# Second attention of a fused four-layer kernel: a row operation and three scalar operations take other places in their engines' order

### Which function is being tuned?

```python
q = _rms_norm((draft_hidden @ Wq.T).reshape(bsz, draft_len, H, HD), q_norm_w).transpose(0, 2, 1, 3)
kv_in = jnp.concatenate([context_hidden, draft_hidden], axis=1)
k = _rms_norm((kv_in @ Wk.T).reshape(bsz, total_len, KVH, HD), k_norm_w).transpose(0, 2, 1, 3)
v = (kv_in @ Wv.T).reshape(bsz, total_len, KVH, HD).transpose(0, 2, 1, 3)
q, k = _rope(q, draft_position_ids), _rope(k, full_position_ids)
scores = jnp.einsum('bhqd,bhkd->bhqk', q, jnp.repeat(k, N_REP, axis=1)) * SCALE
attn = jnp.einsum('bhqk,bhkd->bhqd', jax.nn.softmax(scores, axis=-1), jnp.repeat(v, N_REP, axis=1))
x = x + attn.transpose(0, 2, 1, 3).reshape(bsz, draft_len, H * HD) @ Wo.T
```

### What does the change do?

On DVE, the row operation on `O_BANK` moves from the end of the step to a place ahead of the maximum of the scores, and the second pair of low probability halves moves ahead of the rotation of k and the low half of v. On ACT, the high half of v moves ahead of the logarithm, and the exponential that makes the root (`r`) moves behind the first of the four score exponentials.

```diff
@@ scalar
+        def exponential(u, h):
+            last = eng.activation(s_banks(u)[:, h, :], s_banks(u)[:, h, :], ACT.Exp, bias=bias[:, u % 2, h:h + 1],
+                                  scale=r_q(u)[:, h:h + 1], accum_out=total[:, u % 2, h:h + 1])
+            if h == SHARE - 1:
+                last.then_inc(S["exps"], 1)
...
                 last.then_inc(S["ss_k"], 1)
+                wait(eng, S["attn"], u - 7)
+                eng.activation(v[:, u % 8, 0, :, :], kv_view[:, :, 1, :], ACT.Copy).then_inc(S["v_hi"], 1)
                 eng.wait_ge(S["ss_q"], u + 1)
                 eng.wait_ge(S["ss_k"], u + 1)
                 wait(eng, S["r"], 2 * u)
                 eng.activation(log_ms[:, :], sums[:, u % 2, :], ACT.Ln, scale=1.0 / HEAD_DIM, bias=eps[:, 1:2])\
                    .then_inc(S["r"], 1)
-                wait(eng, S["attn"], u - 7)
-                eng.activation(v[:, u % 8, 0, :, :], kv_view[:, :, 1, :], ACT.Copy).then_inc(S["v_hi"], 1)
-                eng.wait_ge(S["r"], 2 * u + 1)
-                wait(eng, S["bias"], u - 7)
-                wait(eng, S["k_cs"], u - 7)
-                eng.activation(r[:, u % 8, :], log_ms[:, :], ACT.Exp, scale=-0.5).then_inc(S["r"], 1)
...
-            u = unit(s, SCORE)
+            score = unit(s, SCORE)
+            if score is not None:
+                eng.wait_ge(S["bias"], score + 1)
+                wait(eng, S["share"], 2 * (score - 1))
+                exponential(score, 0)
+            u = unit(s, PROJ)
             if u is not None:
-                eng.wait_ge(S["bias"], u + 1)
-                wait(eng, S["share"], 2 * (u - 1))
-                for h in range(SHARE):
-                    last = eng.activation(s_banks(u)[:, h, :], s_banks(u)[:, h, :], ACT.Exp,
-                                          bias=bias[:, u % 2, h:h + 1], scale=r_q(u)[:, h:h + 1],
-                                          accum_out=total[:, u % 2, h:h + 1])
-                last.then_inc(S["exps"], 1)
+                eng.wait_ge(S["r"], 2 * u + 1)
+                wait(eng, S["bias"], u - 7)
+                wait(eng, S["k_cs"], u - 7)
+                eng.activation(r[:, u % 8, :], log_ms[:, :], ACT.Exp, scale=-0.5).then_inc(S["r"], 1)
+            if score is not None:
+                for h in range(1, SHARE):
+                    exponential(score, h)
@@ vector
             if probs is not None:
                 lows(probs, 0)
+            b = batch(s, LAST)
+            if b is not None:
+                eng.wait_ge(S["o"], GROUPS * (b + 1))
+                eng.scalar_tensor_tensor(c.x_rows[:, b, :], O_BANK, 1.0 / (W_SCALE * W_SCALE * P_SCALE * A_SCALE),
+                                         c.x_rows[:, b, :], ALU.mult, ALU.add).then_inc(S["out"], 1)
             if score is not None:
...
+            if probs is not None:
+                lows(probs, 1)
             if proj is not None:
...
-            if probs is not None:
-                lows(probs, 1)
-            b = batch(s, LAST)
-            if b is not None:
-                eng.wait_ge(S["o"], GROUPS * (b + 1))
-                eng.scalar_tensor_tensor(c.x_rows[:, b, :], O_BANK, 1.0 / (W_SCALE * W_SCALE * P_SCALE * A_SCALE),
-                                         c.x_rows[:, b, :], ALU.mult, ALU.add).then_inc(S["out"], 1)
```

### What does the profiler show before the change?

The page is one execution under the profiler, slowest core; times in us unless marked ns, Lnnn a source line. Parts: engine busy times, 40 slices in busy tenths (PEclk is TensorE's granted clock), DMA queues, the critical chain, the costliest instruction groups (busy, mean ns, idle before and its releaser), DMA issues. The chain is left out here.

```text
span 911.2 us, 16830 instructions
## 1 busy us (share of the span) xinstructions
PE 698.8 (77%) x4627; PEld 425.1 (47%) x4627; DVE 731.0 (80%) x1826; ACT 656.7 (72%) x2172; POOL 463.5 (51%) x637
## 2 busy tenths in 40 slices
PE   0194988988366567988898889888988988876776
PEld 0161333333133245665566556555655655643343
DVE  7676688984699378988898889789887978875996
ACT  1665778774399169988798889779887978962542
POOL 1500011122366387767677767667666767621453
PEclk9995899998799799999999999899998999998997
DMA  8303445543045237976676668666776666761245
GB/s 294 124 1 110 128 139 162 158 131 92 20 82 104 41 73 132 145 129 126 115 134 124 120 126 136 103 117 122 134 122 128 116 110 124 133 105 32 45 102 124
DMA packets 321999, 103.91 MB, mean 114 GB/s; under 512 B 286932, under 2 KB 321142, under 8 KB 321654
## 3 DMA queue, kind: packets, MB, share of 16 engines
q1 hardware_dynamic: 321910, 102.89, 54.3%
HBM read 22.10 MB, written 6.29 MB: 31 GB/s over the span
## 5 line engine op out<-in xcount | busy, mean ns | idle before, releaser
L1353 ACT ACTIVATE psum<-psum,arena 128x256 f32<-128x256 f32 x256 | 136.3, 532 | 7.8 <-DVE arena L1401 7.8
L1253 POOL TENSOR_TENSOR arena<-arena 128x512 f32<-128x512 f32 x64 | 81.1, 1268 | 114.4 <-DVE arena L1381 114.3
L1496 PE MATMUL psum<-wo_t,arena 128*128 128x256 f16 x768 | 102.2, 287 | 43.5 <-DVE x_rows L1421 43.4
L1381 DVE TENSOR_TENSOR arena<-psum,arena 128x1024 f32<-128x1024 f32 x64 | 78.4, 1225 | 52.1 <-PE psum L1452 52.1
L1309 ACT ACTIVATE arena<-psum,arena 128x256 f16<-128x256 f32 x256 | 100.3, 474 | 18.0 <-issue 16.3
L1496 PEld LDWEIGHTS psum<-wo_t,arena 128*128 128x128 f16 x768 | 77.6, 102 | 72.7 <-issue 50.5
L1362 DVE SCALAR_TENSOR_TENSOR arena<-psum,arena 128x256 f16<-128x256 f32 x256 | 110.7, 474 | 0.5 <-ACT arena L1309 0.5
L1452 PE MATMUL psum<-wq_t,arena 128*128 128x512 f16 x384 | 98.5, 395 | 13.3 <-DMA arena<-arena 6.7
L1320 ACT ACTIVATE arena<-psum 128x128 f32<-128x128 f32 x256 | 68.0, 299 | 55.2 <-DVE arena L1381 55.2
L1484 PE MATMUL psum<-arena 128*128 128x512 f16 x384 | 94.5, 382 | 15.1 <-DVE arena L1389 14.5
L1474 PE MATMUL psum<-arena 128*128 128x256 f16 x768 | 94.3, 273 | 2.9 <-DMA arena<-arena 1.9
(11 more groups left out here) (189 smaller groups left out, 1679.4 us busy)
## 6 DMA issues: line engine op xcount, KB each, us to landing
arena<-split_scratch SPq DMA_DIRECT2D x96, 64.0 KB, 2.7
arena<-arena SPq DMA_TRANSPOSE x272, 3.2
arena<-in_x SPq DMA_DIRECT2D x32, 128.0 KB, 2.2
split_scratch<-arena SPq DMA_DIRECT2D x32, 128.0 KB, 1.8
arena<-in_L_ffn_w SPq DMA_DIRECT2D x2, 1024.0 KB, 6.8
x_rows<-in_L_xattn_Wq SPq DMA_DIRECT2D x1, 2048.0 KB, 13.6
ctx_t<-in_L_xattn_Wo SPq DMA_DIRECT2D x1, 2048.0 KB, 11.7
arena<-in_ctx SPq DMA_DIRECT2D x16, 128.0 KB, 2.2
```

The lines of the kernel that those rows point to most:

```text
L1253: eng.tensor_tensor(straight(q_rot[:, :, :]), straight(q_cs[:, 0, :, :]), swapped(q_cs[:, 1, :, :]), ALU.add).then_inc(S["q_rot"], 1)
L1353: last = eng.activation(s_banks(u)[:, h, :], s_banks(u)[:, h, :], ACT.Exp, bias=bias[:, u % 2, h:h + 1], scale=r_q(u)[:, h:h + 1], accum_o ...
L1381: eng.tensor_tensor(q_cs[:, :, :, :], Q_BANK.rearrange("p (h d) -> p h d", h=SHARE).unsqueeze(1).broadcast_to([P, 2, SHARE, HEAD_DIM]), tu ...
L1496: mm = eng.matmul(O_BANK, a_t[:, u % 2, a, P * h:P * h + P], c.wo_t[:, w, SHARE * g + h, :], start=(g == 0 and h == 0 and n == 0), stop=(g ...
```

### How long did it take before?

| | |
|---|---|
| median of 3 runs (lowest, highest) | 916.38 us (912.51, 924.61) |
| the profiled execution: time, span | 912.91 us, 911.2 us |
| TensorE busy in the span | 698.8 us (77%) |
| DVE busy | 731.0 us (80%) |
| ACT busy | 656.7 us (72%) |
| GpSimd (POOL) busy | 463.5 us (51%) |
| granted TensorE clock, mean | 0.938 |

### What did the forecast say?

The prediction took TensorE to bound the second attention, plus a wait of 3.1 us per batch for the row operation. 15 x (3.1 - 0.6) = 38 us, from 916.4 to 879 us, 8 in 10 between 867 and 899.

### What happened to the run time?

New time over old: 0.9368, so faster.

| | before | after |
|---|---|---|
| median (lowest, highest) | 917.48 us (912.51, 924.61), 4 runs | 858.76 us (855.51, 867.07), 4 runs |
| ratio after/before, 95% interval | | 0.9368 [0.9276, 0.946] |
| profiled execution: time, span | 912.91, 911.2 us | 859.77, 858.0 us |
| TensorE busy in the span | 698.8 us (77%) | 691.9 us (81%) |
| row operation's starts, first to last | 388.8 to 830.0 us | 383.6 to 776.9 us |

What follows compares the result with a forecast made beforehand.

Steps and rivals of the forecast that it cites:

- This wait should go entirely.: Second attention: TensorE's output projection waits for DVE's row operation, 43.4 us in 14 waits, 3.1 us each; claimed to vanish.
- I give back 0.6 us per batch.: Part of the 3.1 us per batch not kept: three engines over 95% busy, semaphore latencies, batch-only operations, later low value half.
- the 38 us of the sum: Predicted total gain in the second attention: 15 x (3.1 - 0.6) = 38 us, from 916.4 to 879 us.
- The low half of v behind the second lows as a new cost: DVE's low value half comes later, just when TensorE wants the key/value bank: new wait of 0.1 to 0.2 us in some steps.
- feared 0.87 us in each of 64 steps: Strongest opposite case: late low value half delays TensorE, 56 us back against 43 won, about 929 us; chance of slower 0.03.
- I count nothing: ACT's changes close gaps of 0.1 to 0.3 us per step; TensorE does not wait for them, so no gain counted.
- The batch and the floor: Second attention: 29.4 us per batch against 26.1 us of pure TensorE work; the missing 3.3 us is the output projection's wait.

### Why the kernel came out below the forecast range

The measured gain is 59 us (917.5 to 858.8 us). Its main cause is the row operation, which stood last in DVE's step and held back TensorE's output projection once per batch. Moved ahead by itself, it took the kernel from 916.7 to 865.9 us; with the other three moves made and the row operation left at the end of the step, the time stayed at 915.7 us.

- **"This wait should go entirely."** Right. Fourteen waits with 43.4 us together are gone, and the clear batches (from one row operation to the next, with no low clock in between) fell from 30.44 to 27.37 us, 3.07 us each.
- **The term that was missing: the clock.** The prediction priced the wait at its idle time, 3.1 us, and put what it does to the clock at nothing. Yet the 140 us window from which it took the busy times had a mean granted clock of 0.96, and the trace before shows 12 output matmuls at 2.72 us instead of 1.47 behind some of these waits, at a granted clock of 0.50. Five of the twelve full batches took 1.3 to 2.9 us longer for it, 10.0 us in sum. With 12 unused matmuls put into each wait, and the wait kept, these stretches vanished and the kernel took 901.9 us instead of 916.7. This is the larger part of the miss of 20 us against the forecast 879 us.
- **"I give back 0.6 us per batch."** The forecast kept only 2.5 of the 3.1 us, for three nearly full engines. This step failed for the change as a whole, where all 3.07 us were kept: 14 times that is 43 us against the 38 us of the sum, another 5 us of the miss. It held for the row operation alone: that move left 28.03 us per batch, 2.41 of the 3.07 us, as DVE then ran late and the attend matmuls waited 15.5 us for it. Moving the second pair of low probability halves (the second lows) gave this back: both DVE moves together took 27.16 us per batch and 856.4 us. That the engines would be nearly full was right: TensorE, DVE and ACT are busy 98, 95 and 95% of the time from 350 to 740 us.
- **The low half of v behind the second lows as a new cost.** The prediction expected a new wait of perhaps 0.1 to 0.2 us in some steps, and feared 0.87 us in each of 64 steps. The wait is real, 5.2 us in 15 waits of at most 0.4 us, a little longer than expected where it occurs. But the sign of the move was wrong. The prediction saw only what the lows push back, and not the gap that they fill: DVE's next operation used to start 0.29 us after the bias started, when ACT's root exponential had ended, and the lows start after 0.11 us. The feared 0.87 us per step did not come.
- **"I count nothing" for ACT.** Right in size for the whole change: with ACT left as it was the kernel took 856.4 us, with its moves 858.8 us, and 27.16 against 27.37 us per batch. The high half of v ahead of the logarithm changed nothing (27.15 us), so the 0.2 us come with the root. The reason was too short, though. The root behind the first score exponential had DVE wait 0.82 us in a step unless DVE had other work there; with the row operation and ACT's moves, but the lows left behind, the kernel took 890.9 us, 25 us more than without ACT's moves.
- **The batch and the floor.** The prediction took 29.4 us per batch from the first and last start of the row operation. The last three of the 15 intervals are parts of batches that run out (29.25, 26.15, 10.29 us), and five of the others are stretched by the low clock; the clear batch was 30.44 us. That the wait of 3.1 us matched 29.4 - 26.1 = 3.3 us was chance: of 4.3 us above the 26.1 us of pure TensorE work (four steps of 6.52 us), 3.1 were the wait and 1.3 are still there.

The sum, redone for the profiled executions: 14 waits x 3.07 us = 43.0 us, and 10.0 us of low clock, 53.0 us, against 53.2 us between the spans (911.2 and 858.0 us). That it closes to 0.2 us is partly luck. Laid out in time, by the starts of the output projections, the twelve full batches give 46.4 us (375.5 against 329.1), the batch ahead of them 3.7 us, and the two behind them, with one wait and a sixth low-clock stretch, 2.8 us. The last 0.3 us is what is left of 1.2 us won before the second attention began, as the last output projections took 1.0 us longer.

The 59 us between the medians are more than the 53 us between the profiles. The traces show where executions scatter: over the eight kernels profiled the second attention begins between 309.8 and 323.0 us, behind code that is the same in all. Whether this makes up the 6 us was not tried, and the times per batch are the firmer figures.

### What carries over to other kernels?

Price a wait of TensorE by the batch it lengthens, and look at the matmuls right behind it: if the same group takes twice as long there, the wait costs more than its idle time, and unused matmuls in the wait show how much. Where engines have fixed orders, an operation that starts a chain (here the row operation that frees a PSUM bank) goes as early as its input allows, and one that nobody waits for soon (the second lows) goes into the place where its engine would wait for another. A move that delays a producer can be nearly free together with the move that gives its consumer other work (ACT's moves cost 0.2 us per batch here) and dear without it (25 us), so time them apart and together.

### What did the runs show of the hardware?

- Idle times of 3.0 to 3.4 us ahead of a matmul group came with the lower of the two TensorE clocks, there or right behind, in six of 14 cases in the profile before, and in every full batch from the second on in the kernel that kept the wait but had the other moves. The other eight idle times before were as long, 3.09 us; what decides between the two is open. With the idle time cut to 0.4 to 0.7 us by unused matmuls no batch had the lower clock. The kernel with more TensorE work was the faster one by 15 us.
- DVE idled 44.6 us in 53 waits, 0.8 us each, ahead of an operation whose input was late, while the second lows stood behind it; in the kernel with the lows ahead of that operation they started at once. The Trainium skill says in the opening table of "TensorE: Matmul & The Clock Gate" that VectorE's and ScalarE's queues are strict FIFO, TensorE's only partly; the DVE rows agree, and no run here tests TensorE's.
